# Delta-rule scan on eight cores: another bank and other phases for the cross products between supers, and a nearer wait for a super's loads

## The diff under test

The cross products between supers are written to pU instead of pX, in phases 2 and 3 instead of 1 and 3, and the masks on ScalarE move with them. In a phase, they stand behind the output sums and ahead of the fillers (matmuls on constants). The numbering of the events on the two semaphores of the cross products follows the new order, and a block's cross products now wait for the mask of the previous block's cross products alone. The load of super c, from c = 10 on, waits for the z products of super c - 2, which read the buffer that is loaded, and no longer for those of super c - 1. The wait for the cross products of super c - 2 in the same place stays.

```diff
--- before.py
+++ after.py
@@ -835,10 +835,10 @@
 
         def x_no(c, p):
 
-            return p if c == 0 else XS + XALL * (c - 1) + p + min(p // 2, GR)
+            return p if c == 0 else XS + XALL * (c - 1) + p + min(max(p - 2, 0), GR)
 
         def xf_no(c, g):
-            return x_no(c + 1, 2 * g + 1) + 1
+            return x_no(c + 1, 2 + g) + 1
 
 
         def pc(g, c, j):
@@ -959,7 +959,7 @@
                     sp.wait_ge(t_mm, kt_no(c - 2, GR - 1) + 1)
                     if is_q(c - 2):
                         for g in range(GR):
-                            sp.wait_ge(z_mm[g], c - 1)
+                            sp.wait_ge(z_mm[g], c - 2)
                 for dst, src in ((k, k_d), (a, a_d)):
                     sp.dma_start(dst[u][:, :, :], src[:, c]).then_inc(in_done[u], 16)
                 sp.dma_start(b[u][:, :, :, :], b_d[c:c + 1].broadcast_to([P, 2, N, SUP])).then_inc(in_done[u], 16)
@@ -1119,7 +1119,10 @@
                     pe.wait_ge(kx_done, c + 1)
                     pe.wait_ge(kb_done, c + 1)
                     pe.wait_ge(in_done[u], loads(c))
-                after(pe, x_out, x_no(c, GR * j + g))
+                if j or g:
+                    pe.wait_ge(x_out, x_no(c, GR * j + g - 1) + 1)
+                elif c:
+                    pe.wait_ge(x_out, x_no(c - 1, XS - 1) + 1)
                 for i in range(1 + is_q(c)):
                     last = pe.matmul(pX[0:CB, i * HG * rem:(i + 1) * HG * rem], kx[:, j, HEADS[g], :].rearrange("p n t -> p (n t)"),
                                      kbq[u][:, i, HEADS[g], (j + 1) * BLK:], start=True, stop=True)
@@ -1128,12 +1131,15 @@
             def cross_super(c, g):
 
                 Q = 1 + is_q(c + 1)
-                after(pe, x_out, xf_no(c, g))
+                if g:
+                    pe.wait_ge(x_out, xf_no(c, 0) + 1)
+                for i in range(GR):
+                    after(pe, s_sum[i], min(SUMS * (c - 1) + 1, SUMS * (LAST - 1)))
                 for t in range(TG):
                     hs = slice(g * HG + t * TILE, g * HG + (t + 1) * TILE)
                     for i in range(Q):
                         at = (t * Q + i) * P
-                        last = pe.matmul(pX[:, at:at + P], k[c % 2][:, hs, :].rearrange("p n t -> p (n t)"),
+                        last = pe.matmul(pU[:, at:at + P], k[c % 2][:, hs, :].rearrange("p n t -> p (n t)"),
                                          kbq[(c + 1) % 2][:, i, hs, :], start=True, stop=True)
                 last.then_inc(x_mm, 1)
 
@@ -1201,7 +1207,7 @@
                 elif g:
                     pe.wait_ge(s_sum[0], SUMS * c + 1)
                 else:
-                    after(pe, s_sum[1], SUMS * c - 1)
+                    pe.wait_ge(x_out, xf_no(c, GR - 1) + 1)
                 at, half = slice(SUP * i, SUP * (i + 1)), u_bank(g, i % 2)[:, i // 2 * TG * D:]
                 for t in range(TG):
                     last = pe.matmul(half[:, t * D:(t + 1) * D], kS[c % 2][at, g * TG + t, :], wF[g][at, t, :], start=True, stop=True)
@@ -1274,8 +1280,8 @@
                         o_sum_some(c - 1, O_SUMS[p])
                     else:
                         stay_busy(FILL_CROSSED.get(p, 0))
-                    if more and p in (1, 3):
-                        cross_super(c, p // 2)
+                    if more and p in (2, 3):
+                        cross_super(c, p - 2)
                     stay_busy((FILLQ if is_q(c) else FILLS)[p] * (not summed))
             o_sum_last()
 
@@ -1329,7 +1335,7 @@
                 act.wait_ge(x_mm, xf_no(c, g) + 1)
                 after(act, c_mm[g], NB * c)
                 masked(XF[g][:, :, 0:Q, :].rearrange("p t i (n s) -> p t i n s", n=TILE),
-                       pX[:, 0:TG * Q * P].rearrange("p (t i n s) -> p t i n s", t=TG, i=Q, n=TILE), mask_t, x_out)
+                       pU[:, 0:TG * Q * P].rearrange("p (t i n s) -> p t i n s", t=TG, i=Q, n=TILE), mask_t, x_out)
 
             act.wait_ge(consts, CONSTS)
             order_k(0)
@@ -1358,8 +1364,8 @@
                         copy_decays(c)
                     if more and p in (4, 5):
                         copy_k(c + 1, p - 4)
-                    if more and p in (1, 3):
-                        xf_mask(c, p // 2)
+                    if more and p in (2, 3):
+                        xf_mask(c, p - 2)
                     if more and p == XS:
                         ends(c + 1)
 
```

## The computation

```python
x = x + 0.5 * ffn(layernorm(x))
x = x + attn(layernorm(x))          # 16 heads, 128 x 128 state, T = 512
x = x + 0.5 * ffn(layernorm(x))

# in attn, per head, over the 512 steps:
sk = S @ k_t
err = sk - v_t
S = S * a_t[:, None] - (b_t * err)[:, None] * k_t[None, :]
o_t = S @ q_t
```

## Baseline

| what | us |
|---|---|
| median of 3 runs | 1148.69 (1145.81 to 1210.4) |
| profiled execution | 1145.61, span 1143.9 on the slowest core |
| cross products into X and XF and their masks | from 466.6 to 975.3 |
| PE busy | 953.1 (83%) |
| DVE busy | 865.7 (76%) |
| POOL busy | 675.8 (59%) |
| ACT busy | 556.3 (49%) |
| granted clock, slowest core | 0.925 |

### Its profile

One profiled execution on the slowest core, in us unless ns is written; L12 is line 12 of the kernel. 1 busy time (PEld: TensorE's weight loads), 2 busy tenths in 40 slices (PEclk: granted clock), 3 DMA queues, 4 the chain that ended last, 5 costly groups with the idle time before them and its releaser, 6 DMA issues. The chain is left out here.

```text
span 1143.9 us, 16067 instructions; the slowest of 8 cores (1123.1 to 1143.9 us)
## 1 busy us (share of the span) xinstructions
PE 953.1 (83%) x4497; PEld 608.0 (53%) x4497; DVE 865.7 (76%) x2279; ACT 556.3 (49%) x1513; POOL 675.8 (59%) x751
## 2 busy tenths in 40 slices
PE   1678777779999994588889888898878988888998
PEld 1223232258888884155556555555644655456484
DVE  4999999768888885689996898888887787754110
ACT  4988888346665562355554555443443343212110
POOL 6577768245445550667784669958898797521000
PEclk9987879889999998699995999999998999788999
DMA  3522231122938655755544346456555644039100
GB/s 92 165 85 100 69 106 65 47 73 93 266 129 222 179 154 160 220 118 170 157 149 145 118 140 224 170 157 185 173 178 158 185 155 130 31 136 346 56 1 18
DMA packets 117320, 157.93 MB, mean 138 GB/s; under 512 B 5760, under 2 KB 96992, under 8 KB 111856
## 3 DMA queue, kind: packets, MB, share of 16 engines
q1 hardware_dynamic: 115216, 138.55, 39.8%
q10 hardware_dynamic: 2016, 18.35, 4.9%
HBM read 129.97 MB, written 26.92 MB: 137 GB/s over the span
## 5 line engine op out<-in xcount | busy, mean ns | idle before, releaser
L1315 ACT ACTIVATE sc_X<-sc_pX,sc_mask 64x16 f32<-64x16 f32 (+4 forms) x768 | 138.7, 274 | 95.5 <-PE sc_pC L1176 92.3
L245 POOL TENSOR_SCALAR f_lev<-f_m,f_less,f_half_of 128x1024 uint16<-128x1024 int32 (+2 forms) x102 | 143.8, 1460 | 63.5 <-DVE f_m L357 63.5
L546 POOL TENSOR_TENSOR pr_wl<-ab_w,pr_wh 128x512 fp32r<-128x512 f32 x80 | 103.3, 1302 | 96.4 <-ACT pr_wh L618 96.4
L1237 PE MATMUL sc_pW<-sc_busy 128*128 128x512 bf16 x480 | 141.8, 406 | 15.8 <-POOL sc_mask_t L1027 15.8
L271 PE MATMUL f_pgu<-f_xnT,f_lev 128*128 128x512 f32 (+1 forms) x176 | 100.6, 737 | 35.0 <-DVE f_lev L380 35.0
L723 DVE SCALAR_TENSOR_TENSOR pr_y<-pr_pp,pr_cw,pr_y 128x511 f32<-128x511 f32 (+1 forms) x144 | 95.0, 660 | 30.9 <-ACT pr_y L645 27.5
L593 PE MATMUL pr_pp<-pr_xh,pr_wl 128*128 128x512 f32 (+2 forms) x320 | 114.3, 357 | 0.0
L593 PE MATMUL pr_pp<-pr_xh,pr_wh 128*128 128x512 f32 (+2 forms) x320 | 111.1, 347 | 0.0
L593 PE MATMUL pr_pp<-pr_xl,pr_wh 128*128 128x512 f32 (+2 forms) x320 | 111.0, 347 | 0.0
L320 ACT ACTIVATE f_lev<-f_m,f_half_of,f_less 128x1024 uint16<-128x1024 int32 (+2 forms) x68 | 92.5, 1462 | 0.1
L271 PEld LDWEIGHTS f_pgu<-f_xnT,f_lev 128*128 128x128 f32 (+1 forms) x176 | 40.4, 235 | 94.8 <-issue 62.8
(11 more groups left out here) (217 smaller groups left out, 2362.7 us busy)
## 6 DMA issues: line engine op xcount, KB each, us to landing
sc_Gr<-gk_d SPq DMA_DIRECT2D x64, 448.0 KB, 8.5
ab_w<-in_W ACTq DMA_DIRECT2D x14, 1280.0 KB, 6.2
sc_Gq<-gq_d SPq DMA_DIRECT2D x8, 2048.0 KB, 7.7
sc_Ab<-al_d SPq DMA_DIRECT2D x14, 1024.0 KB, 4.7
sc_b<-b_d SPq DMA_DIRECT2D x16, 512.0 KB, 6.3
f_idx<-in_idx SPq DMA_DIRECT2D x15, 512.0 KB, 4.3
ou_gu<-gu_d SPq DMA_DIRECT2D x1, 5504.0 KB, 38.9
gu_d<-f_lev SPq DMA_DIRECT2D x10, 512.0 KB, 2.9
```

The lines of the kernel that those rows point to most:

```text
L245: pool.tensor_scalar(words[:, h::2], m0[u][:, 0:w], less[:, j, h:h + 1], half_of[:, j, 0, h:h + 1], ALU.mult, ALU.add).then_inc(side_done, 1)
L546: pool.tensor_tensor(wl[h % 2][:, i, :, :], w[h % 2][:, i, :, :], wh[h % 2][:, i, :, :].bitcast(F32), ALU.subtract)\
L1237: pe.matmul(pW[:, :], busy[:, 0:P], busy[:, :], start=True, stop=True)
L1315: ins = act.activation(dst[..., n, :], src[..., n, :], ACT.Copy, scale=mask_[:, n:n + 1])
```

## Measured

Slower: a run takes 2.6% more time than it did.

The changed kernel takes 1180.69 us in the median of 6 runs (from 1175.11), against 1150.75 us for the kernel before in its 6 runs. The ratio is 1.026, with a 95% interval of 1.022 to 1.0301: slower by 2.6%, about 30 us. The profiled execution took 1175.11 us, its slowest core 1173.4 us.

A forecast was written before the change was run, and what follows sets the result against it. No engine is full in the scan; a loop of waits through VectorE, TensorE and ScalarE's copy to wS binds. Late copy +8, other supers -2 and loads -3 sum to +3 us: 1151 us, range 1137 to 1161.

The forecast's parts named there:

- The step that failed: Scan, phase 2: moved cross products no longer sit 0.79 us until the XF masks have emptied pX.
- The freed bank in phase 2: Phase 2: without the wait for pX, and with ScalarE's copy no longer behind the masks, the correction comes about 0.8 us sooner.
- The late copy of phase 3: Query supers 9 to 14: products and masks put ScalarE's copy for phase 3 1.4 us later; about +8 us.
- The other supers: Nine supers outside 9 to 14: fillers follow the products and masks fit beside them; 0.2 us gained in each, -2 us.
- The earlier loads: Query loads: end most of GpSimd's 38.1 us of waiting, but TensorE waited only 2.9 us for the key copy; about -3 us.
- The strongest way to the other side: VectorE or fillers hide phase 3's late copy, phase 2 keeps 0.8 us over 15 supers (12 us), loads give 3: near 1135 us.
- The slow side: Whole kernel: the outcome slower by over 2%, given a chance of 0.03.

## Afterwards

### Why the prediction was wrong

The forecast was 1151 us, from 1137 to 1161, within 2%. Measured was 1180.69 us, 2.6% slower (1.022 to 1.0301).

**The main cause of the loss** is the granted clock of TensorE. (A super is 32 steps of the scan; those from 8 on carry queries.) With the cross products between supers gone from the end of phase 1, TensorE idles 1.84 us (supers 2 to 8) or 2.31 us (supers 9 to 14, with queries and output sums) there while VectorE solves, and behind it the clock falls from 2.4 to 1.2 GHz, for 3 to 7 us in most supers and 17 us in some. In supers 9 to 14 it did so in 48 of 48 cases on the 8 cores, against 13 in the kernel before. Two runs show it from both sides. With nine fillers (matmuls on constants) instead of three in that place, and the change otherwise whole, the kernel took 1139.81 us, 41 us less than the changed kernel. With the three fillers of that place taken out of the kernel before, and no part of the change in it, it took 1206.71 us, 4.4% or about 50 us more than the kernel before beside it (1152.72 us), with the same fall to 0.50 around 1.59 or 1.75 us of idle time. By the Trainium skill, "TensorE: Matmul & The Clock Gate", section "HAM oscillation — how this bites in real kernels", a loop whose TensorE waits between short bursts pays for the fall and the return in every turn; the traces here agree, with the wait in supers 2 to 14 on all 8 cores and a fall in each of them but super 8, where half of the cores have none. That section's case waits for loads; here it is 1.84 to 2.31 us of waiting for VectorE.

**The step that failed** is the one that took the products out of phase 1. The prediction counted what that freed (0.79 us of waiting in phase 2) and asked nothing of the 1.16 us of matmuls that went: they stood in a stretch in which TensorE had 1.00 us of idle time already, in the row that the prediction itself rests on. Taking work off an engine that waits there frees no time, since VectorE's rows come when they come; it joins the idle times before and behind the work into one of 2.31 us. The prediction took TensorE's durations from full clock everywhere and had no term for the clock at all, in the sum or in the range.

**The freed bank in phase 2** was right in its mechanism and too large in its size. The correction of phase 2 was to come 0.8 us sooner, and in 15 supers on the way to 1135 us. VectorE's idle time before it takes that correction was 0.52 us in supers 9 to 14 of the kernel before where the clock held, and none in supers 2 to 7; with nine fillers it is none in supers 9 to 14. So what VectorE could gain at that correction was about 0.5 us in these supers, and nothing in supers 2 to 7.

**The late copy of phase 3** (products and masks between the output sums and the copy, 1.4 us later in six query supers, 8 us) was right in its size where the clock holds. VectorE's wait there is 2.54 us with nine fillers and 1.12 us before, 1.42 us more, in five of the six supers; in the first of them it is 1.28 us instead of 0.92 us. With the products in the new bank but back in phases 1 and 3 the wait is 0.87 us in most of these supers, and that kernel took 1132.85 us, 7 us under the one with nine fillers. The two kernels differ in the fillers and the loads too, and their intervals overlap, so the 7 us agree with the term of 8 us and don't prove it.

**The other supers** were forecast to gain 0.2 us each, as fillers follow the products. Those fillers are of phase 2; phase 1 kept three, and there the same idle time of 1.84 us opened. On the changed kernel's core 1, supers without queries take 28.6 to 34.0 us from key copy to key copy, where on core 5 of the kernel before most take 27.3. Here the estimate has the wrong sign. With nine fillers most take 27.4 us, so the 0.2 us doesn't show with the clock held either.

**The earlier loads** (3 us gained) agree with what they did alone: a ratio of 0.9966 (0.9936 to 0.9996), about 4 us, with an interval that holds 1 us as well as 7. They were to end most of GpSimd's 38.1 us of waiting for the queries; alone they left 13.0 to 23.8 us of it, about half.

**The strongest way to the other side** was named as 1135 us, faster, because VectorE or the fillers would hide the late copy of phase 3. With the clock held by nine fillers the change as a whole gives 1139.81 us, near that number but not by that way: the copy isn't hidden, as VectorE still waits 2.54 us, and the 0.8 us of phase 2 isn't there in every super. That the numbers lie near each other is luck as far as the runs show. The slow side, which the clock decided, was priced at 3%.

### What to carry to other kernels

A matmul that stands in another engine's wait costs nothing there and may be what holds the clock. Before it is moved, add up the idle time of TensorE on both sides of it and its own duration, look in the trace at what the clock does behind idle times of that sum, and put fillers in its place if it falls. When the same instructions show more busy time after a change, as PE did here with 979.6 us instead of 953.1, look at the clock before looking for contention.

### What the runs showed that was not expected

The step between mostly harmless and always harmful idle time was small here. In supers 2 to 7, on 8 cores, the clock fell in 16 of 48 cases behind 1.40 us (products in the new bank, phases as before), and in all 48 around 1.59 us (the kernel before without its three fillers) and 1.84 us (the changed kernel). Yet in super 8 of the changed kernel the wait is 1.84 us too and four of 8 cores have no fall. What TensorE did around the wait differs between these cases, so the traces don't say that the length alone decides.

The kernel before, though tuned with fillers, still had such falls, in 13 of 48 cases in supers 9 to 14. Nine fillers instead of three at one place, on top of the change, left 1 of 48 and a kernel 1.2% faster than before (0.9884). The new bank with the old phases kept 13 of 48 and was 1.8% faster (0.9817), so its gain doesn't come from fewer falls there. TensorE's 0.78 us of waiting for the masks in phase 2 is gone in it; how the 1.8% divides isn't shown.
